# Weight loads dealt out anew over an attention and mixture-of-experts kernel on eight cores

## The chip, the cores and the metric

The kernel runs on the 8 cores of one Trainium2 chip, each core on its own 2048 tokens (with 8 tokens of context on either side) of a batch of 2 x 8192. Every core runs the same program, and no core waits for another. The metric is the device time of the slowest core in microseconds (us).

A core has TensorE (PE; its weight loads are PEld), VectorE (DVE), ScalarE (ACT), GpSimd (POOL) and SyncE (SP). SP and POOL issue all transfers here: SP on a hardware queue, POOL on a software queue, which alone can cast float32 to bfloat16 on the way and add into memory. Both queues are served by the same 16 DMA engines of the core.

## The reference, cut to what matters

```python
q = _ln(silu(x @ Wq).reshape(B, L, H, D), q_g, q_b)          # 16 heads of 64
kv = silu(x @ Wkv)
k = _ln(kv[..., :C].reshape(B, L, H, D), k_g, k_b)           # head norm of k
v = kv[..., C:]
wp = silu(x @ Wwin + bwin)                                   # width and sharpness
scores = stack([einsum('blhd,blhd->blh', q, k_pad[:, w:w+L]) for w in range(17)])
attn = softmax(scores * SCALE - (1 - soft_mask) * 10000)     # over 17 neighbours
x = layernorm(x + silu((attn-weighted v) @ Wout))
# feed-forward: 8 experts of width 512, the best 2 for each token, and a shared one of 1024
h = silu(x @ Wg[e]) * (x @ Wu[e]);  eo = h @ Wd[e]
out = sum over 2 experts of rw * eo + (silu(x @ Sg) * (x @ Su)) @ Sd
x = layernorm(x + out)
```

## The kernel before

The program is written out by hand for each engine: an engine runs its instructions in the order of the code, and semaphores order the engines. It has four stages.

**Attention steps.** A loop of NS = 27 steps `s` runs on every engine. Tokens are cut into 19 tiles of 112. In steps 0 to 19 each step projects two of the eight feature chunks of q and two of k (`proj`, L693) for a unit of 448 tokens, so that four steps make a unit. Tile `s-4` has its scores computed (L792), written by SP to HBM (`scdram<-sw`) and read back as a diagonal band (`band<-scdram`), tile `s-5` goes through the softmax on DVE (`softmax_a`, L1261 and on), is written to HBM zero-padded (`awdram`) and read back as `wide`, and tile `s-6` is transposed (L815) and multiplied by the values (L829). Values (L704) follow four steps and the output projection (L716) seven steps behind. DVE works in order: in step 5 it must finish the softmax of tile 0 before it copies out the next normed q (L1225), and TensorE's `normed` (L740) waits for that copy.

**Head norm of k.** Every fourth step the sums of a unit are read from PSUM (`unit_stats`, v_stp), POOL and ACT make the factors, and POOL leaves them in `kt`. SP writes `kt` to `ktdram` (116 partitions, 4 runs of 32 floats each, L540), then reads 17 shifted rows for each token as `rkb` (L506), and only then the band (L555). `stat_k` (L772, L775) takes columns 116*j to 116*j+115 of a chunk, so that table row 116*j+p comes from partition p.

**Weights.** All weights come as float32 and are cast by POOL's queue. WV, WO, WQ and WK lie in the last 64 KB of each partition; WQ and WK each hold 8 chunks. The shared expert's gate and up weights (`SGU`) later lie in the same 32 KB, so their loads begin in step 20, when the last projection is done. `precast` and `precast_down` are casts from HBM to HBM (`wgbdram`, `wdbdram`; 1 MB written each, 16 in all) for experts 3 to 7 and down weights 2 to 7; POOL issues one a step in steps 3 to 18. POOL's part of a step ends with `penalty_b`, which waits for `rkb`. The table `FILL` says how many of the 32 shared-expert pieces (`shared`, L896 and L906, 8 matmuls each) TensorE does at five places of a step: 24 in steps 21 to 26, and 8 after the steps.

**Experts and end.** After routing, 39 tiles of 128 tokens go through the experts (L1040): POOL gathers their rows (L2140), TensorE turns them (L1021), and POOL adds the weighted results into `x1dram` in two halves (L2158, DMA `x1dram<-yh,toks`), each waiting for the same half's addition before it. Beside tiles 18 to 24 POOL loads the shared down weights (`SD`, L2049), and near the end SP loads the shared hidden values (`hs`, L632). Last comes the shared down projection (L1134) with the second norm.

## Time and profile before

| what | value |
|---|---|
| median of 3 runs | 1023.49 us (1020.66 to 1027.7) |
| profiled execution, time | 1033.7 us |
| its span, slowest core | 1032.1 us (cores 1016.4 to 1032.1) |
| PE busy | 828.6 us, 80% |
| POOL's queue (q0) | 74.98 MB, 49.3% of 16 engines' span |
| SP's queue (q1) | 98.74 MB, 33.0% |
| HBM | 152.12 MB read, 82.66 MB written |

The profile is of one execution on core 0. Times count from the start of the span. A share of the DMA engines near or above 1 says that they always had work. The stages are the loads and steps 0 to 4 (0 to 86 us), the rest of the steps (to 627), routing (to 668), expert tiles (to about 970), and the end.

### The profile page before, as it was taken

How to read it: one execution, taken by the hardware profiler on the slowest of the kernel's cores; microseconds unless marked ns; L12 is line 12 of the kernel's file. 1: busy time of each engine (PE TensorE's matmuls, PEld its weight loads, DVE VectorE, ACT ScalarE, POOL GpSimd, SP SyncE). 2: the span in 40 equal slices, each digit the busy share in tenths (PEclk: the TensorE clock that was granted, in tenths of full speed). 3: DMA queues.
4: the chain of work that ended last, by engine and by line, in shares of the span. 5: the costliest groups of instructions: out<-in, count | busy, mean ns of one | idle time of the engine just before them, and what ended most of it. 6: DMA issues, size and time to landing. Idle time of an engine off the chain costs nothing.

```text
span 1032.1 us, 19339 instructions; the slowest of 8 cores (1016.4 to 1032.1 us)
## 1 busy us (share of the span) xinstructions
PE 828.6 (80%) x5783; PEld 448.0 (43%) x5783; DVE 439.1 (43%) x956; ACT 364.3 (35%) x602; POOL 348.3 (34%) x452
## 2 busy tenths in 40 slices
PE   0895097998989888973998998896999789967696
PEld 0552054565545555641544443442454344433242
DVE  2230255676656746763645425522333232312253
ACT  0243143654545554562422232121222222212165
POOL 5010123222333432252221022224675566634333
PEclk9999599898989987986999999998999999989898
DMA  9999979899887877548656289999888888988786
GB/s 168 156 165 164 128 153 171 142 185 176 167 180 163 194 170 185 173 125 199 150 116 135 66 154 206 288 289 238 125 133 153 153 127 133 128 163 157 171 287 244
DMA packets 85061, 174.96 MB, mean 170 GB/s; under 512 B 13732, under 2 KB 31780, under 8 KB 84708
## 3 DMA queue, kind: packets, MB, share of 16 engines
q0 software_dynamic: 38096, 74.98, 49.3%
q1 hardware_dynamic: 46868, 98.74, 33.0%
q8 instruction: 54, 0.88, 0.4%
q14 instruction: 43, 0.35, 0.2%
HBM read 152.12 MB, written 82.66 MB: 227 GB/s over the span
## 4 chain that ended last, share of the span: by engine, by line
DMA 37%; PE 34%; issue 11%; DVE 7%; POOL 6%; ACT 4%; DVEq 0%; POOLq 0%; SPq 0%; ACTq 0%
DMA x1dram<-yh,toks 19%; PE ps L693 7%; PE ps L1134 5%; DMA SGU<-Su 4%; PE ps L704 4%; DMA band<-scdram 3%; DMA scdram<-sw 3%; PE ps L896 3%; PE ps L716 3%; PE ps L906 3%; DMA ktdram<-kt 3%; ACT sw L1734 2%; DMA WK<-Wk 2%; POOL x1dram L2158 2%; PE ps L815 1%
## 5 line engine op out<-in xcount | busy, mean ns | idle before, releaser
L2158 POOL DMA_INDIRECT x1dram<-yh,toks x78 | 122.5, 1571 | 120.7 <-DMA x1dram<-yh,toks 88.5
L1040 PE MATMUL ps<-wall,xgT 128*128 x624 | 153.1, 390 | 4.1 <-DMA wall<-wgbdram 2.4
L1617 DVE TENSOR_SCALAR yh<-ps,probs 128x512 f32<-128x512 f32 x39 | 29.3, 751 | 166.6 <-DMA x1dram<-yh,toks 160.3
L1040 PE MATMUL ps<-wall,hTt 128*128 x312 | 76.6, 390 | 23.8 <-DVE yh L1617 14.0
L1040 PEld LDWEIGHTS ps<-wall,xgT 128*128 128x128 bf16 x624 | 59.7, 100 | 64.4 <-issue 12.1
L1874 ACT ACTIVATE yh<-ps,probs 128x512 f32<-128x512 f32 x39 | 26.8, 687 | 165.0 <-DMA x1dram<-yh,toks 82.7
L693 PE MATMUL ps<-XT,WQ 128*128 128x448 bf16 (+1 forms) x320 | 68.0, 363 | 20.3 <-DMA WK<-Wk 20.3
L1734 ACT COPY sw<-ps 112x512 f32<-112x512 f32 (+1 forms) x76 | 76.9, 1118 | 16.0 <-PE ps L792 10.8
L704 PE MATMUL ps<-WV,XT 128*128 128x512 bf16 x304 | 77.7, 404 | 3.4 <-ACT kr L1725 3.4
L896 PE MATMUL ps<-XT,SGU 128*128 128x512 bf16 x256 | 65.6, 402 | 15.2 <-DMA SGU<-Su 13.9
L2028 POOL TENSOR_SCALAR ust<-ust 128x1 f32<-128x1 f32 x16 | 4.5, 281 | 216.1 <-DVE ust L1331 216.1
L693 PE MATMUL ps<-XT,WK 128*128 128x464 bf16 (+1 forms) x320 | 72.3, 374 | 0.0
L1134 PE MATMUL ps<-SD,hs 128*128 128x512 bf16 x256 | 57.7, 389 | 9.2 <-DVE xs L1637 9.2
L906 PE MATMUL ps<-XT,SGU 128*128 128x512 bf16 x256 | 62.6, 389 | 0.2 <-issue 0.2
L1040 PEld LDWEIGHTS ps<-wall,hTt 128*128 128x128 bf16 x312 | 30.8, 99 | 68.5 <-issue 44.4
L716 PE MATMUL ps<-WO,XT 128*128 128x512 bf16 x256 | 60.2, 379 | 0.0
L1783 ACT ACTIVATE sil<-ps 128x512 f32<-128x512 f32 x32 | 19.0, 598 | 92.7 <-PE ps L896 85.0
L1361 DVE TENSOR_TENSOR hsb<-sil,ps 128x512 bf16<-128x512 f32 x32 | 21.8, 683 | 69.5 <-PE ps L906 65.0
L2140 POOL DMA_INDIRECT xg<-xbdram,toki x39 | 39.6, 1016 | 34.1 <-PE ps L1021 13.0
L1261 DVE TENSOR_TENSOR band<-band,rkb 112x272 f32<-112x272 f32 (+1 forms) x19 | 10.5, 553 | 95.0 <-DMA band<-scdram 95.0
L693 PEld LDWEIGHTS ps<-XT,WQ 128*128 128x128 bf16 x320 | 30.6, 105 | 45.2 <-issue 24.7
L815 PE MATMUL ps<-sb_ident,wide 112*128 112x112 bf16 (+1 forms) x304 | 26.7, 236 | 23.5 <-DVE att L1233 15.6
(232 smaller groups left out, 1464.6 us busy)
## 6 DMA issues: line engine op xcount, KB each, us to landing
scdram<-sw SPq DMA_DIRECT2D x36, 448.0 KB, 9.9
wall<-wgbdram SPq DMA_DIRECT2D x5, 2048.0 KB
xr<-x SPq DMA_DIRECT2D x16, 512.0 KB, 8.5
x1dram<-xr SPq DMA_DIRECT2D x16, 512.0 KB, 7.1
xs<-x1dram SPq DMA_DIRECT2D x16, 512.0 KB, 5.5
out<-xs SPq DMA_DIRECT2D x16, 512.0 KB, 3.7
wide<-awdram SPq DMA_DIRECT2D x18, 448.0 KB, 5.4
wdbdram<-Wd POOLq DMA_DIRECT2D x6, 1024.0 KB, 14.7
```

The costliest lines, as they stand in the source:

```text
L693: ins = pe.matmul(pP[use % 2][:, 0:w], W[:, 1024 * c + 128 * k:1024 * c + 128 * k + 128], xt(k, col, w), start=k == 0, stop=k == 7)
L704: ins = pe.matmul(pP[use % 2][:], xt(k, TQ * i, 128), WV[:, 1024 * k + 512 * gi:1024 * k + 512 * gi + 512], start=k == 0, stop=k == 7)
L716: ins = pe.matmul(pP[use % 2][:], xt(k, 128 * m, 128), WO[:, 1024 * k + 512 * gi:1024 * k + 512 * gi + 512], start=k == 0, stop=k == 7)
L815: ins = pe.transpose(pTb[:, TQ * t:TQ * t + n], view(wide[i % 2], 1024 * w + t, [[8, 128]], n), ident[0:n, 0:n])
L896: ins = pe.matmul(g[:], SGU[:, at + 128 * c:at + 128 * c + 128], xt(c, 512 * tb, 512), start=c == 0, stop=c == 7)
L906: ins = pe.matmul(u[:], SGU[:, at + 4096 + 128 * c: at + 4096 + 128 * c + 128], xt(c, 512 * tb, 512), start=c == 0, stop=c == 7)
L1040: ins = pe.matmul(out, lhsT, w.bitcast(BF16), start=first, stop=last)
L1134: ins = pe.matmul(b[z][:], hs[:, TOK * c + 128 * m: TOK * c + 128 * m + 128], SD[:, 1024 * c + 512 * z: 1024 * c + 512 * z + 512], start=c ...
L1617: v.tensor_scalar(yh[2 * (t % 2) + 1][:], dpair[1][:], probs[:, t:t + 1], None, ALU.mult).then_inc(v_y, 1)
L1734: ins = a.copy(view(sw[w], 4 * h, [[1, 4], [8, 128]], n), view(pS[h], 0, [[128, 4], [1, 128]], n))
L2140: q.indirect_dma_start(out=xg[t % 3][:], out_offset=None, in_=xb_dram, in_offset=bass.IndirectOffsetOnAxis(ap=toki[:, t:t + 1], axis=0)).t ...
L2158: q.indirect_dma_start(out=half_rows, out_offset=bass.IndirectOffsetOnAxis(ap=toks[z][:, t:t + 1], axis=0), in_=yh[2 * (t % 2) + z][:], in ...
```

## The change

- **One place.** WQ and WK become one tile `WQK` with the layout of `SGU` (`pair_at`): chunks 2j and 2j+1 of q and k lie where the same chunks of Sg and Su go. The loads of chunk pair j of Sg and Su are issued in step 17+j, after the last projection from that place. `FILL` now starts in step 20; it still holds 24 pieces.
- **Loads at the start.** The four zero fills (2 MB, from `wide`) wait for all of Wq and Wk. The xT pieces 2, 3 and 4 are issued by POOL in steps 4, 8 and 12, Wout in two halves in steps 5 and 6. Wv and Wout get runs of at most 4096.
- **Casts in HBM later.** `precast` moves to steps 7 to 16, `precast_down` to steps 20 to 23, and Sd is cast in HBM too (2 of 1 MB, step 24) and loaded by SP after tiles 17, 19, 21 and 23.
- **Table.** `stat_k` takes every fourth column, so that table row 4*p+j comes from partition p, and `ktdram` is written in one run of 512 B for each partition. The last unit has 4 times 68 rows in place of 116, 116 and 40.
- **Shared rows.** `hsdram` and `hs` are laid out by blocks of 512 tokens; the load back is in 4 KB runs in place of 1 KB.
- **Waits.** `attention_left` goes from ACT and comes later on DVE, after the second of the 8 last pieces.

```diff
-FILL = {21: (0, 0, 1, 1, 0), 22: (1, 1, 0, 1, 1), 23: (1, 1, 0, 1, 1),
-        24: (1, 1, 0, 1, 1), 25: (1, 1, 1, 1, 1), 26: (1, 1, 1, 1, 1)}
+FILL = {20: (0, 0, 1, 1, 0), 21: (0, 1, 1, 1, 0), 22: (1, 0, 1, 1, 0),
+        23: (1, 1, 0, 1, 1), 24: (1, 1, 0, 1, 1), 25: (1, 1, 0, 1, 1),
+        26: (1, 1, 0, 1, 1)}
+def pair_at(c, z):
+    return 8192 * (c // 4) + 4096 * z + 1024 * (c % 4)
...
+            sp.wait_ge(m_wqk[3], 32)
             for j in range(3):
                 sp.dma_start(out=aw_dram[j], in_=wide[0][:]).then_inc(m_zero, 16)
...
                     sp.dma_start(out=bass.AP(kt_dram[u].tensor, 0,
-                                             [[32, 116], [116 * 32, nj], [1, 32]]),
-                                 in_=view(kt[u % 2], 0, [[32, nj], [1, 32]], 116)
-                                 ).then_inc(m_kt[u % 2], 16)
+                                             [[128, 116], [1, 128]]),
+                                 in_=kt[u % 2][0:116, :]).then_inc(m_kt[u % 2], 16)
...
+            sp.wait_ge(p_dn, 16)
+            for z in range(4):
+                sp.wait_ge(p_gu, 18 + 2 * z)
+                sp.dma_start(out=SD[:, 2048 * z:2048 * z + 2048],
+                             in_=sdb_dram[:, 2048 * z:2048 * z + 2048]
+                             ).then_inc(m_sd, 16)
             def load_hidden(tb):
-                sp.dma_start(out=view(hs, 512 * tb, [[TOK, 8], [1, 512]]),
-                             in_=bass.AP(hs_dram.tensor, 512 * tb,
-                                         [[8 * TOK, 128], [TOK, 8], [1, 512]])
+                sp.dma_start(out=hs[:, 4096 * tb:4096 * tb + 4096],
+                             in_=hs_dram[:, 4096 * tb:4096 * tb + 4096],
+                             max_dma_last_dim=ROWB
                              ).then_inc(m_hl[tb], 16)
...
                     pe.matmul(pST[0:w, col:col + 4],
-                              kr[u % 2][:, 464 * c + 116 * j:464 * c + 116 * j + w],
+                              view(kr[u % 2], 464 * c + j, [[4, w]]),
                               selk[:], start=True, stop=True)
...
+                if s in (4, 8, 12):
+                    load_xT(s // 4 + 1)
+                if s in (5, 6):
+                    load_wo(s - 5)
+                if 7 <= s < 17:
+                    precast(s - 7)
+                if 17 <= s < 21:
+                    q.wait_ge(p_P, P_USE[("k", 2 * s - 1)] + 1)
+                    load_w(SGU, Sg_h, 0, s - 17)
+                    load_w(SGU, Su_h, 1, s - 17)
+                for n in {20: (0,), 21: (1, 2), 22: (3, 4), 23: (5,)}.get(s, ()):
+                    precast_down(n)
+                if s == 24:
+                    precast_shared(0)
+                    precast_shared(1)
...
-                if s == 20:
-                    q.wait_ge(p_P, P_USE[("k", 39)] + 1)
-                    for j in range(2):
-                        load_shared(0, j)
-                        load_shared(1, j)
-                if 21 <= s < 23:
-                    load_shared(0, s - 19)
-                    load_shared(1, s - 19)
```

In the rows below, a row is an instruction's line, its operation and its tiles. POOL at the start, from its first load on, before:

```order
5 L1919 DMA XT<-xT 128x8x464
6 L1925 DMA WQ<-Wq 128x2x1024
...
15 L1919 DMA XT<-xT 128x8x448
16 L1936 DMA WV<-Wv 128x8192
17 L1919 DMA XT<-xT 128x8x448
18 L1938 DMA WO<-Wout 128x8192
19 L1919 DMA XT<-xT 128x8x448
20 L1919 DMA XT<-xT 128x8x336
21 L2034 DMA wgbdram<-Wg 128x4x1024
22 L1994 TENSOR_TENSOR mst<-stc 112x64
```

and in the change, up to the first half of Wout in step 5:

```order
5 L1929 DMA XT<-xT 128x8x464
6 L1936 DMA WQK<-Wq 128x2x1024
...
15 L1929 DMA XT<-xT 128x8x448
16 L1952 DMA WV<-Wv 128x8x1024
17 L2006 TENSOR_TENSOR mst<-stc 112x64
...
23 L1929 DMA XT<-xT 128x8x448
24 L1961 TENSOR_SCALAR shp<-wpt 112x16
...
32 L1980 TENSOR_TENSOR pen<-pen,rkb 112x272
33 L1941 DMA WO<-Wout 128x4x1024
```

Behind Wv nothing stands in POOL's queue until the unit's statistics (`mst`) have been worked on; the third xT piece is issued just before the table of step 4, and Wout's first half behind the instruction that waits for `rkb`.

TensorE in step 20, before, from the scores to the output projection's first half:

```order
956 L792 MATMUL ps<-kr,qr 112x128 x16
957 L815 MATMUL ps<-sb_ident,wide 128x112 x16
958 L829 MATMUL ps<-att,vr 64x112 x16
959 L704 MATMUL ps<-WV,XT 128x512 x16
960 L848 MATMUL ps<-sb_ident,xhi 128x128 x8
961 L716 MATMUL ps<-WO,XT 128x512 x8
```

and in the change:

```order
972 L803 MATMUL ps<-kr,qr 112x128 x16
973 L826 MATMUL ps<-sb_ident,wide 128x112 x8
974 L907 MATMUL ps<-XT,SGU 128x512 x8
975 L917 MATMUL ps<-XT,SGU 128x512 x8
976 L826 MATMUL ps<-sb_ident,wide 128x112 x8
977 L840 MATMUL ps<-att,vr 64x112 x8
978 L907 MATMUL ps<-XT,SGU 128x512 x8
979 L917 MATMUL ps<-XT,SGU 128x512 x8
980 L840 MATMUL ps<-att,vr 64x112 x8
```

Two shared pieces (`SGU`) now stand between the transposes and the value products of step 20, where none stood.

## Rows read from the trace of the kernel before

**Rows 1.** the page: the span, and the DMA engines in 40 slices

```profile
span 1032.1 us, 19339 instructions; the slowest of 8 cores (1016.4 to 1032.1 us)
...
DMA  9999979899887877548656289999888888988786
```

**Rows 2.** the chain that ended last: start us, us, what

```profile
3.49 24.37 DMA WK<-Wk
...
81.72 21.46 DMA ktdram<-kt
103.72 15.68 DMA band<-scdram
...
130.10 2.92 PE ps L693 x8
...
621.70 10.64 DMA xbdram<-xhi
...
654.35 1.73 PE ps L896 x8
```

**Rows 3.** timeline of PE, step 5: start us, us, what [idle before]

```profile
127.72 0.53 PE L740 MATMUL ps<-sq,mb 128*128 128x448 bf16 x1 [30.45 <-DVE qr L1225]
```

**Rows 4.** DMA issues of the whole run: count, KB each, median us to landing

```profile
wdbdram<-Wd POOLq DMA_DIRECT2D x6, 1024.0 KB, 14.7
...
WV<-Wv POOLq DMA_DIRECT2D x1, 2048.0 KB, 60.8
WO<-Wout POOLq DMA_DIRECT2D x1, 2048.0 KB, 80.4
...
awdram<-wide SPq DMA_DIRECT2D x3, 512.0 KB, 16.8
```

**Rows 5.** waits of the whole run: us, times, longest

```profile
PE ps L896 <- DMA SGU<-Su: 13.9, 3, 11.4
```

**Rows 6.** windows: busy PE, PEld, DVE, ACT, POOL; granted clock, DMA share, GB/s

```profile
0.00:28.00 28.00, 1.41 (x6) 1.35 (x6) 5.58 (x24) 1.28 (x1) 12.91 (x21) 1.00 0.92 168
243.00:272.00 29.00, 25.44 (x192) 14.56 (x192) 19.47 (x41) 12.42 (x22) 9.70 (x17) 0.82 0.91 190
323.00:344.00 21.00, 20.07 (x192) 12.39 (x192) 14.18 (x29) 12.51 (x22) 6.74 (x10) 1.00 0.80 167
432.00:452.00 20.00, 16.34 (x173) 11.09 (x173) 15.13 (x33) 11.56 (x20) 8.43 (x15) 1.00 0.54 158
452.00:470.00 18.00, 12.87 (x111) 7.34 (x107) 8.24 (x15) 12.74 (x20) 4.95 (x8) 0.81 0.29 71
470.00:508.00 38.00, 22.55 (x157) 11.59 (x158) 17.91 (x33) 11.04 (x17) 13.59 (x20) 0.73 0.78 185
452.00:600.00 148.00, 116.69 (x765) 58.05 (x762) 72.90 (x166) 47.92 (x75) 31.57 (x47) 0.87 0.53 128
```

**Rows 7.** timeline of PE, step 8

```profile
178.99 0.67 PE L815 MATMUL ps<-sb_ident,wide 112*128 112x112 bf16 x8 [1.93 <-DMA wide<-awdram]
```

**Rows 8.** timeline of PE, the first expert tile

```profile
665.72 0.61 PE L1021 MATMUL ps<-sb_ident,xg 128*128 128x128 bf16 x8 [1.02 <-DMA xg<-xbdram,toki]
```

**Rows 9.** timeline of POOL: additions of the expert tiles, first half of a tile

```profile
754.58 1.57 POOL L2158 DMA_INDIRECT x1dram<-yh,toks  x1 [0.55 <-issue]
...
778.55 1.57 POOL L2158 DMA_INDIRECT x1dram<-yh,toks  x1 [0.48 <-issue]
...
795.20 1.58 POOL L2158 DMA_INDIRECT x1dram<-yh,toks  x1 [3.16 <-DMA x1dram<-yh,toks]
...
801.12 1.63 POOL L2158 DMA_INDIRECT x1dram<-yh,toks  x1 [0.31 <-issue]
...
861.51 1.58 POOL L2158 DMA_INDIRECT x1dram<-yh,toks  x1 [0.90 <-issue]
...
891.08 1.58 POOL L2158 DMA_INDIRECT x1dram<-yh,toks  x1 [0.60 <-issue]
...
949.88 1.57 POOL L2158 DMA_INDIRECT x1dram<-yh,toks  x1 [1.58 <-DMA x1dram<-yh,toks]
```

More of the change, by code:

```diff
@@ L1575, in prog_vector @@
             pick(1)
-            attention_left(v)
             for k in range(NFILL, 32):
@@ L1581, in prog_vector @@
                 if k == NFILL + 1:
+                    attention_left(v)
                     tiles_of_experts()
@@ L1841, in prog_scalar @@
             dpair = (pA, pST)
-            attention_left(a)
             for k in range(NFILL, 32):
```

86 lines of the change are left out of this document (36 added, 50 removed).

## The prediction

> **What bounds the kernel now.** Start with the page [rows 1]: a span of 1032.1 us with the DMA engines busy at nine tenths over most of the first eighth and again in slices 25 to 28 (619 to 722 us). An average names no bound, so the chain that ended last comes next, in order of time [rows 2]. It opens with 24.4 us until the first Wk piece is down. At 81.7 us comes the store of the head-norm table: 21.5 us, for 58 KB. Behind it the band load takes 15.7 us. Who pays is seen on TensorE: its `normed` waits 30.45 us once [rows 3], for DVE, which stands in order in the softmax of tile 0; and its shared pieces wait 13.9 us in three places for SGU, 11.4 us of it at once [rows 5]. The windows tell the rest [rows 6]: attention steps take 20 to 21 us when TensorE is busy throughout (323 to 344), and 29 us when a round trip through HBM comes late and the clock falls (243 to 272: mean 0.82). Step 21 takes 38 us (470 to 508). From 452 to 600 us the DMA engines are busy only 0.53 of the time. So: the start and steps 4 and 5 are bound by DMA, steps 8 to 20 by TensorE with late round trips, steps 21 to 23 by the SGU loads, the first expert tiles by DMA again, later tiles by the chain of additions at 6.0 us a tile (from 754.58 to 778.55 are four tiles [rows 9]).
>
> **Start: -7.5 us.** The zero fills take 16.8 us to land beside the first weights [rows 4]. They write 2 MB, where TensorE's first matmul, at 27.9 us, waits for 1.9 MB of xT, Wq and Wk. Over the first 28 us the engines move 168 GB/s [rows 6], so 2 MB is worth 12 us if it all goes ahead of the first Wk piece, and 0 if it all goes behind. The fills ran beside it, piece by piece, and were not quite done with it: a bit over half, 7.5, with the ends 0 and 12. From there to the table the chain stays with TensorE, so the later pieces come in time and the gain holds. The fills now lie beside xT's second piece and Wv. The bytes ahead of Wv's last are the same, so it lands near 70 us as before (60.8 us from its issue near 10 us [rows 4]); it is wanted in step 4, at whose end the table store stands, 81.7 - 7.5 = 74 us. That is tight, no more.
>
> **The first table: -31 us.** POOL's queue holds Wout before (80.4 us to landing, past 90 us), three xT pieces and a cast [rows 4], so store and band load run beside a full queue. Now it holds, at 74 us, the tail of the third xT piece only. Wout's first half stands behind `penalty_b`, which waits for `rkb`, and so can't collide. The table store comes to between almost nothing (its bytes alone) and 5.4 us (a quarter of 21.5 for a quarter of the runs): 4.5. The band load comes to about 5, a third of 15.7, as the scores' own store before it must land too. From the band (103.72 + 15.68 = 119.4) to `normed` (127.7) are 8.3 us of DVE's work [rows 2, 3], which stay. In the old frame `normed` can go at 81.7 + 4.5 + 5 + 8.3 = 99.5 us. TensorE arrives at 127.7 - 30.4 = 97.3, so 2 of 30.4 us stay: -28.4. After the stall eight matmuls of 464 columns take 2.92 us, where eight of 512 take 1.73 [rows 2]; two such groups and the small ones between come to 3 us more: -31. Ends: -15 (store and load at half their present length) and -34.
>
> The trace shows that the store's length doesn't follow its bytes: 58 KB took 21.5 us, while 2 MB of Wv took 60.8 [rows 2, 4]. The Trainium skill ("DMA: Bandwidth & Descriptors", on why a DMA increments its semaphore by 16) says that a transfer uses the largest number up to 16 that divides its slowest dimension: for 116 rows, 4 engines. By that rule 116 runs an engine become 29, and 21.5 us would become 5.4 even in a full queue; by bytes it would change nothing. The sum lies between.
>
> **Steps 6 and 7: -3 us.** They have less beside them (Wout, 1 MB a step into the core's memory, in place of casts and backlog). No row prices that but the late step, 29 - 21 = 8 us [rows 6]: between 0 and one such, a third of it taken.
>
> **Steps 8 to 19: +2 us.** One 1 MB cast or load a step in both versions; the two xT pieces at steps 8 and 12 are new, and so is the load of step 19, which had none (432 to 452: DMA 0.54, 20 us; with a cast 0.80, 21 us [rows 6]). That is 1 us for step 19 and 1 for the two pieces, as they are smaller than a cast: +2. Ends: one late step fewer (-8) and one more (+8).
>
> **Strided statistics: +3 us.** `stat_k` now loads every fourth column. The nearest row reads every eighth: 8 transposes with a 112-column load in 0.67 us [rows 7] against 8 of 128 unstrided columns in 0.61 us [rows 8]: 84 against 76 ns each. 8 ns for 320 loads is 2.6 us. Ends 0 and 6.
>
> The Trainium skill ("SBUF — State Buffer", the note on cachelines) holds that a stride of up to 8 bf16 elements is free. These rows disagree by 8 ns a load; by the page this term would be 0 and the time 3 us less.
>
> **Steps 20 to 26: -22 us.** The waits for SGU, 13.9 us, go [rows 5], since its last chunk is issued in step 20. The clock behind them (0.73 in step 21 [rows 6]) gives back 3 to 4 us. Two pieces (four groups of 1.73 us [rows 2], 7 us) move into step 20, where TensorE idles 5 us (12.9 of 18 busy [rows 6]): another 4 to 5. What is late next is the round trip of scores and band, as in every step. Against it stand the casts: from step 20 to 24 POOL's queue gets 8 MB of casts and 3 MB less of SGU. A cast took 14.7 us to land [rows 4], but in engine time the step with a cast held 0.80 x 21 = 16.8 us and the one without 0.54 x 20 = 10.8, so 6 us each [rows 6]. 5 MB more is 30 us of engine time in a stretch that has 0.47 x 148 = 70 us free. It fits, with backlog. Ends: -30, and -6 if each of the 8 casts costs its neighbours 2 us.
>
> **Routing: -1 us.** The last transfer that `attention_left` waits for, the rows into `xbdram`, lands at 621.70 + 10.64 = 632.3 us [rows 2]. DVE's picks of the experts end there too, so DVE loses nothing by the wait; only ACT's silu of the next piece comes late by it, and DVE takes that up. Ends 0 and -2, as the piece is one short operation.
>
> **Sd: -3 us.** From 801.12 to 861.51 eight tiles take 60.4 us, 12.4 above 6.0 each [rows 9]: four SD loads of 0.5 MB, 3.1 each. Just before, SP's one load of 1 MB of bf16 (down weights of expert 7, after tile 15) stretched two tiles to 16.7 us (778.55 to 795.20): 4.7 for 1 MB, 2.3 for half. 12.4 - 9.3 = 3. Ends 0 and -9 (POOL's four issues leave the chain, and half the source bytes go).
>
> **Shared rows: 0.** Seven tiles from 891.08 to 949.88 take 58.8 us, 16.8 above 42 [rows 9], for 4 MB: 4.2 a MB, no more than the 4.7 of the load in 4 KB runs. So longer runs needn't give anything. Ends 0 and -8.
>
> **Sum.** -7.5 - 31 - 3 + 2 + 3 - 22 - 1 - 3 = -62.5. On the profiled 1033.7 us that is 971.2. That execution lies 10.2 above the median of 1023.49, so the median forecast is 961.
>
> **Rivals.** (1) The casts come too late. By then steps 20 to 26 are bound by POOL's queue: load_gate_up(3) waits for all 18 casts, and experts 1 and 2 stand behind Sd's casts. For it: the slices from 619 us on are full already [rows 1], and the attention would end 22 us sooner. Against it: 70 us free before. Price: the gain of steps 20 to 26 is given back in the first tiles, 961 + 22 = 983. Chance 0.20. (2) The table isn't freed: Wv and the third xT piece still lie beside it, as Wv lands only some 4 us before the store. Half the stall stays, 15 us, with a low clock, 2 more: 978. Chance 0.12. (3) The zero fills were not what held the start, and the change there does nothing: 968. Chance 0.08. (4) Better: the late steps (29 us) vanish too, four of 8 us: 929. Chance 0.08. (5) Slower: scores, band and `wide` miss their step wherever a cast or load lies beside them, and TensorE's clock falls each time, 8 us a step. Before, 5 of the 15 steps 8 to 22 are such. The gain is gone when 8 of the other 10 join them; with all ten 961 + 80 = 1041. For it: doubled casts in steps 21 and 22, new loads in 17 to 20. Against it: steps with a cast beside them run in 21 us today. Chance 0.04. The forecast itself has 0.48, 950 to 972.
>
> **Range and chances.** The cases reach from 929 to 1041. Leaving out rival 5 and half of rival 4, with the tails of the unknown ends, gives 930 to 992. A measurement of this kernel tells about 1% (10 us) from no change. Faster by over 1% are all cases but rival 5 and an unforeseen clash: 0.92; within 1% 0.04; slower 0.04.
>
> **What would show it.** First L693 matmul at 20 to 21 us; table store under 6 us and a wait of L740's successor under 5 us; no wait for SGU; step 21 near 22 us; the eight tiles beside SD at under 7.2 us each; those beside `hs` unchanged. It is wrong if steps 20 to 24 grow past 25 us each, or if the first tiles wait for `wall`.

## Result, and the profile after

The changed kernel takes 992.9 us (median; three executions, 992.15 to 992.93) against 1023.6 us for the kernel before in the same comparison: ratio 0.9695, 95% interval 0.9653 to 0.9737. A fourth execution, of 1022.43 us, had one die at a lower clock and is left out of that ratio. So the change is faster by 31 us, where 62.5 were forecast.

The page of the changed kernel, slowest core: the line of the span, and the DMA engines in 40 slices.

```profile
span 991.3 us, 19373 instructions; the slowest of 8 cores (968.1 to 991.3 us)
...
DMA  9987688877897657899987999999889878897686
```

The stretch from step 20 to SP's first load of expert gate and up weights covers about slices 18 to 24 in both kernels. Before (452 to 627 us) they held 4, 8, 6, 5, 6, 2 and 8 tenths [rows 1]; now (422 to 595 us) they hold 9, 9, 9, 8, 7, 9 and 9. That is the first place to look.

The chain that ended last in the changed kernel, in order of time (start us, us, what):

```profile
3.49 18.20 DMA WQK<-Wk
...
76.74 3.59 DMA ktdram<-kt
80.86 2.41 DMA band<-scdram
...
151.78 11.61 DMA ktdram<-kt
163.92 6.90 DMA band<-scdram
...
436.34 10.48 DMA ktdram<-kt
447.34 5.17 DMA band<-scdram
...
626.09 15.76 DMA hsdram<-hsb
```

The first rows answer to [rows 2]: the first Wk piece is down 6.2 us earlier, the first table's store takes 3.59 us and not 21.46, the band behind it 2.41 and not 15.68. But the store of the second table, at 151.78 us, takes 11.61 us, and that of the last one, at 436.34, takes 10.48. At 626.09 a store of the shared rows, 15.76 us, has come into the chain of routing.

Windows of the changed kernel, columns as in [rows 6]. They are the first matmul's wait, steps 8 and 9, steps 20, 21 and 22, and the whole stretch from step 20 to SP's first load of expert gate and up weights:

```profile
0.00:22.00 22.00, 1.48 (x7) 1.45 (x8) 5.91 (x24) 1.28 (x1) 9.28 (x16) 1.00 0.89 127
139.00:201.00 62.00, 47.73 (x350) 27.36 (x349) 30.22 (x58) 25.32 (x45) 16.95 (x29) 0.83 0.85 166
422.00:452.00 30.00, 21.70 (x163) 11.23 (x161) 11.60 (x23) 14.55 (x23) 11.08 (x19) 0.90 0.85 147
452.00:484.00 32.00, 22.91 (x156) 11.45 (x157) 17.93 (x34) 12.38 (x19) 9.05 (x16) 0.87 1.00 196
484.00:516.00 32.00, 25.52 (x162) 12.01 (x161) 15.24 (x29) 9.58 (x15) 4.44 (x6) 0.87 0.92 166
422.00:595.00 173.00, 139.16 (x915) 68.59 (x913) 83.02 (x187) 57.12 (x89) 37.69 (x59) 0.93 0.93 170
```

Steps 20 to 22 take 30 to 32 us each with the DMA engines at 0.85 to 1.00; 20 and 21 were forecast near 20 and 22, and steps of over 25 us here were the sign by which the prediction was to be known as wrong. Nobody waits for SGU there, but for something new, as the waits of the whole run and TensorE's timeline (start us, us, what, idle before) show:

```profile
PE ps L917 <- DVE lgall L1363: 21.2, 3, 10.7
```

```profile
91.99 0.53 PE L751 MATMUL ps<-sq,mb 128*128 128x448 bf16 x1 [5.42 <-DVE qr L1236]
...
456.73 3.38 PE L917 MATMUL ps<-XT,SGU 128*128 128x512 bf16 x8 [10.72 <-DVE lgall L1363]
...
483.71 3.54 PE L917 MATMUL ps<-XT,SGU 128*128 128x512 bf16 x8 [4.37 <-DVE lgall L1363]
```

TensorE's shared gate and up piece (L917) stands idle behind DVE's `logits`, which stands in DVE's order behind the softmax, which waits for the band. It is the same late round trip at one remove. The first row of the timeline answers to [rows 3]: `normed` in step 5 waits 5.42 us, where it waited 30.45.

DMA issues of the changed kernel (count, KB each, median us to landing):

```profile
wdbdram<-Wd POOLq DMA_DIRECT2D x6, 1024.0 KB, 20.8
...
wall<-Wu POOLq DMA_DIRECT2D x3, 1024.0 KB, 23.0
...
WV<-Wv POOLq DMA_DIRECT2D x1, 2048.0 KB, 58.6
WO<-Wout POOLq DMA_DIRECT2D x2, 1024.0 KB, 11.8
...
awdram<-wide SPq DMA_DIRECT2D x3, 512.0 KB, 12.4
```

Wout lands in 11.8 us a half, where the whole took 80.4 [rows 4]; the casts of down weights take 20.8 us where they took 14.7.

POOL's additions in the expert tiles, answering to [rows 9]:

```profile
761.03 1.57 POOL L2166 DMA_INDIRECT x1dram<-yh,toks  x1 [0.91 <-DMA x1dram<-yh,toks]
...
816.74 1.57 POOL L2166 DMA_INDIRECT x1dram<-yh,toks  x1 [1.07 <-DMA x1dram<-yh,toks]
...
859.78 1.57 POOL L2166 DMA_INDIRECT x1dram<-yh,toks  x1 [0.60 <-issue]
...
913.52 1.55 POOL L2166 DMA_INDIRECT x1dram<-yh,toks  x1 [3.23 <-issue]
```

The eight tiles beside the loads of Sd (from 761.03) take 55.7 us, 60.4 before. The seven beside the loads of hs (from 859.78) take 53.7, 58.8 before.

**Where the time went, over all cores.** A single core's trace varies by some 10 us, so the stages are averaged over the eight cores. The borders are instructions that every core has: SP's issues of the scores' stores (step 4 has the first), its first load of expert gate and up weights (here: the load), POOL's first and last additions. Times in us, in the profiled executions; "s8" is step 8's start. The last five rows come from other chips, on which the mean span of the kernel before was 1011.3 us (Wout early), 1022.0 (the next three) and 1015.4 (the last); for the other experiments it was 1015.2. The chip of the first two rows is not on record.

```
kernel                     s8   s8-9  s10-19 s20-21 s22-load  to 1st add.  tiles  tail  mean span
before                  175.7   48.4   222.1   55.2   119.4       54.1     280.7  68.1    1023.6
changed                 139.8   54.6   219.9   57.4   110.8       57.3     269.1  68.5     977.4
 change of each         -35.9   +6.2    -2.2   +2.2    -8.6       +3.2     -11.6  +0.4     -46.2
no late casts           139.6   54.0   222.1   46.4   102.7       54.9     271.9  68.0     959.5
logits first            139.5   53.7   220.5   57.3   108.2       58.6     270.8  68.1     976.7
casts in steps 7 to 12  144.7   68.1   252.7   46.8   103.0       56.2     273.3  68.1    1013.1
old places of pieces    140.4   53.4   217.7   57.0   118.7       53.9     272.4  68.3     981.7
xT in steps 10 and 14   138.9   44.7   226.2   57.4   113.4       58.3     270.8  68.0     977.6
zero fills at once      142.1   54.5   218.7   58.0   112.5       58.1     272.4  67.7     984.0
old table               138.9   53.6   220.9   57.5   112.4       58.6     271.5  67.8     981.3
Sd by POOL              139.0   54.1   217.7   58.6   114.0       56.9     278.6  68.3     987.2
Wout early              148.4   53.7   221.3   57.3   111.0       57.3     271.2  68.4     988.5
old rows                140.0   53.6   222.0   58.2   113.2       60.1     275.5  68.2     990.8
one cast a step         140.6   46.4   223.2   51.2   103.3       83.3     268.8  68.0     984.8
casts last              139.4   54.2   222.1   47.6   103.0      132.3     260.0  68.1    1026.6
logits first, old table 138.0   55.4   221.0   58.6   109.1       61.5     271.7  67.8     983.2
```

The table also shows how far a stage strays by itself. Kernels whose edit doesn't touch it take 217.7 to 222.1 us in steps 10 to 19, 225.5 to 229.1 from step 20 to the first addition, and 269.1 to 273.3 in the tiles. Smaller differences in these stages say nothing.

The profiled pair differs by 46.2 us in the mean of the cores, by 40.8 in the slowest core and by 31 in the timed medians. Two things lie between. The profiled execution of the kernel before was a long one: its time was 1033.7 us against a median of 1023.6, and its mean span 1023.6 against 1016.1 over 40 other executions (on four chips). And the changed kernel's slowest core lies further above the mean of its cores (13.9 us, 8.5 before). By means over many executions (979.8 us for the changed kernel, three executions) the gain is 36 us. No row tells in which stage the profiled execution of before lost its 8 us.

### The profile page after: what moved, and what is told of

It is laid out like the page before. It is cut to its first block, busy times and chain, and to the rows that moved or that the text cites. A ratio compares the mean times of both kernels' runs of the same rounds, so it can differ in the third digit from the quotient of the medians.

```text
span 991.3 us, 19373 instructions; the slowest of 8 cores (968.1 to 991.3 us)
## 1 busy us (share of the span) xinstructions
PE 829.9 (84%) x5799; PEld 457.7 (46%) x5799; DVE 439.2 (44%) x956; ACT 364.7 (37%) x602; POOL 345.3 (35%) x451
## 4 chain that ended last, share of the span: by engine, by line
PE 40%; DMA 35%; issue 9%; DVE 8%; ACT 5%; POOL 2%; DVEq 1%; SPq 0%; POOLq 0%; ACTq 0%
DMA x1dram<-yh,toks 20%; PE ps L704 8%; PE ps L1146 5%; DMA scdram<-sw 4%; PE ps L727 4%; DMA band<-scdram 4%; PE ps L1051 4%; PE ps L715 4%; PE ps L917 3%; DMA ktdram<-kt 3%; ACT sw L1745 3%; PE ps L907 2%; DMA WQK<-Wk 2%; DMA hsdram<-hsb 2%; PE ps L826 1%
## 5 line engine op out<-in xcount | busy, mean ns | idle before, releaser
L704 PE MATMUL ps<-XT,WQK 128*128 128x448 bf16 (+3 forms) x640 | 139.4, 367 | 14.1 <-DMA WQK<-Wk 14.1
L1051 PE MATMUL ps<-wall,xgT 128*128 x624 | 150.1, 384 | 1.0 <-issue 1.0
L704 PEld LDWEIGHTS ps<-XT,WQK 128*128 128x128 bf16 x640 | 62.2, 104 | 65.3 <-issue 24.2
L917 PE MATMUL ps<-XT,SGU 128*128 128x512 bf16 x256 | 65.3, 401 | 21.4 <-DVE lgall L1363 21.2
L1745 ACT COPY sw<-ps 112x512 f32<-112x512 f32 (+1 forms) x76 | 76.9, 1119 | 15.5 <-PE ps L803 15.2
L715 PE MATMUL ps<-WV,XT 128*128 128x512 bf16 x304 | 73.6, 388 | 2.8 <-ACT kr L1736 2.8
L907 PE MATMUL ps<-XT,SGU 128*128 128x512 bf16 x256 | 62.5, 388 | 1.4 <-ACT sil L1794 1.4
L2148 POOL DMA_INDIRECT xg<-xbdram,toki x39 | 39.4, 1010 | 35.9 <-PE ps L1032 15.3
L917 PEld LDWEIGHTS ps<-XT,SGU 128*128 128x128 bf16 x256 | 25.7, 102 | 55.4 <-issue 28.3
L1618 DVE TENSOR_TENSOR hb<-sg,ps 128x512 bf16<-128x512 f32 x39 | 26.7, 684 | 47.5 <-PE ps L1051 47.4
L1867 ACT ACTIVATE sg<-ps 128x512 f32<-128x512 f32 x39 | 23.3, 596 | 62.9 <-PE ps L1051 62.9
L1736 ACT ACTIVATE vr<-ps 128x512 bf16<-128x512 f32 x38 | 22.7, 596 | 64.2 <-PE ps L715 64.2
## 6 DMA issues: line engine op xcount, KB each, us to landing
wdbdram<-Wd POOLq DMA_DIRECT2D x6, 1024.0 KB, 20.8
```

Source lines behind the costliest of these rows:

```text
L704: ins = pe.matmul(pP[use % 2][:, 0:w], WQK[:, at + 128 * k:at + 128 * k + 128], xt(k, col, w), start=k == 0, stop=k == 7)
L715: ins = pe.matmul(pP[use % 2][:], xt(k, TQ * i, 128), WV[:, 1024 * k + 512 * gi:1024 * k + 512 * gi + 512], start=k == 0, stop=k == 7)
L907: ins = pe.matmul(g[:], SGU[:, at + 128 * c:at + 128 * c + 128], xt(c, 512 * tb, 512), start=c == 0, stop=c == 7)
L917: ins = pe.matmul(u[:], SGU[:, at + 4096 + 128 * c: at + 4096 + 128 * c + 128], xt(c, 512 * tb, 512), start=c == 0, stop=c == 7)
L1051: ins = pe.matmul(out, lhsT, w.bitcast(BF16), start=first, stop=last)
L1745: ins = a.copy(view(sw[w], 4 * h, [[1, 4], [8, 128]], n), view(pS[h], 0, [[128, 4], [1, 128]], n))
```

## Theories

Theory A: the casts that were moved into steps 20 to 24 cost what the step order there should have gained. The DMA engines' free time isn't free for a step whose path goes through HBM twice, and the casts need more of it than was counted. Rivals: the pieces that moved into step 20 and the order of DVE (logits behind softmax) hold these steps, whatever the casts do; or steps 8 and 9, where an xT piece and a cast meet the table's store, are the loss. For the parts that gained, the question is which edit did it.

## Experiments

**1. Without the late casts.** The eight casts in steps 20 to 24 are left out, and SP's wait for them ahead of its first load with them. Down weights of experts 2 to 7 and of the shared expert are then read, at the same sizes and times, from gate weights that have been cast, so the output is not the reference's.

```diff
-for n in {20: (0,), 21: (1, 2), 22: (3, 4), 23: (5,)}.get(s, ()):
+for n in ():
     precast_down(n)
-if s == 24:
-    precast_shared(0)
-    precast_shared(1)
```

> The changed kernel without its eight casts of steps 20 to 24 (six of Wd, two of Sd). It leaves them out: the down weights of experts 2 to 7 and of the shared expert are then read from cast gate weights, so the output isn't the reference's. Theory A (these casts stretch the round trips through HBM of steps 20 to 23, table, scores and band, and that ate the gain): steps 20, 21 and 22, 30, 32 and 32 us in the changed kernel, come down to 20 to 23 each, the table store of step 20 from 10.5 to under 4 us, and the whole to about 965 us. Theory B (the time is lost because the second half of a shared piece stands behind DVE's logits, which stand behind the softmax, whatever the casts do): steps 20 to 22 stay at 27 us or more, the whole at 980 or more.

Measured: 970.2 us, ratio 0.9431 (0.9379 to 0.9482): 27 us faster than the changed kernel by the ratios, 20 by the mean spans (960.1 against 979.8). Windows of this kernel (core 7; the changed kernel's above are of core 4), two of them at the times at which the changed kernel's steps 21 and 22 stand above, the third from its step 20 to its first load of gate and up weights:

```profile
452.00:484.00 32.00, 31.68 (x235) 16.24 (x233) 22.86 (x43) 13.79 (x22) 9.83 (x14) 1.00 0.39 113
484.00:516.00 32.00, 27.26 (x191) 13.93 (x190) 18.17 (x44) 8.98 (x14) 3.40 (x5) 0.95 0.47 116
420.00:571.00 151.00, 134.88 (x943) 68.33 (x940) 83.88 (x188) 59.38 (x92) 33.98 (x54) 0.99 0.59 145
```

TensorE is at its full clock in the first and busy for 31.7 of 32 us, where the changed kernel has 22.9. Theory A holds, with the time 5 us above its figure. The wait that went with the casts held nothing: in the changed kernel the last of the eight had landed 21 to 28 us before SP's first load, on every core. What the casts do to the round trips is seen in the small transfers themselves, from issue to landing in steps 20 to 22, mean of the eight cores, in us:

| kernel | scores' store | rkb | band | probabilities' store | wide | together |
|---|---|---|---|---|---|---|
| before | 5.6 | 3.9 | 3.9 | 2.4 | 5.4 | 21.2 |
| changed | 13.1 | 7.7 | 6.6 | 10.0 | 5.9 | 43.3 |
| no late casts | 4.9 | 3.0 | 3.7 | 2.3 | 5.1 | 19.1 |

The store of step 20's table goes the same way: 2.3 us before, 5.9 in the changed kernel (10.48 on its slowest core), 2.0 here.

The third row of the windows prices a cast: the engines are busy for 0.59 x 151 = 89 us here and for 0.93 x 173 = 161 us with the casts, 72 us for eight or 9 each, against the 6 of the prediction. Over all cores it is 86.3 against 158.9 us. Of these 72.6 us 63.7 are on POOL's queue, 8 a cast; the other 8.9 are on SP's, which moves the same bytes (14 MB) in packets that take 106 ns in place of 88. The stage table says where the path paid: 11.0 us in steps 20 and 21, 8.1 behind them, 2.4 in routing.

**2. Logits first.** From step 20 on, DVE computes the logits ahead of the next tile's softmax.

```diff
+first = s >= 20
+if first and turn_of(s - 1) is not None:
+    logits(turn_of(s - 1))
 if i5 is not None:
     softmax_a(i5)
-if turn_of(s - 1) is not None:
+if not first and turn_of(s - 1) is not None:
     logits(turn_of(s - 1))
```

> The changed kernel with DVE's logits ahead of the softmax in steps 20 and later, so that TensorE's shared pieces don't wait for the band. Theory A: the 21 us that TensorE waits for the logits in three places turn into waits of the same steps for the band or the scores, since the late round trips still set the step; gain 0 to 6 us. Theory B: the waits go, and with them 15 to 20 us: about 975 us.

Measured: 992.3 us, ratio 0.9611 (0.9537 to 0.9685), an interval that overlaps the changed kernel's. Steps 20 and 21 take 57.3 us (57.4): the wait for `logits` was a symptom, as theory A of this run said. The five small transfers of steps 20 to 22 still take 43.8 us together, and TensorE's transposes now wait for `wide` (10.0 us in two places in the changed kernel):

```profile
PE ps L826 <- DMA wide<-awdram: 18.5, 5, 10.2
```

**3. The down casts early.** The six casts of down weights move into steps 7 to 12, beside the casts of gate and up weights.

```diff
-for n in {20: (0,), 21: (1, 2), 22: (3, 4), 23: (5,)}.get(s, ()):
+for n in ((s - 7,) if 7 <= s < 13 else ()):
     precast_down(n)
```

> The changed kernel with the six casts of Wd issued in steps 7 to 12, as a second cast in each, in place of steps 20 to 23; Sd's stay in step 24. Theory A: steps 20 to 22 fall to about 21 to 24 us (20 to 25 us gained), but steps 7 to 12 now have two casts each and pay some of it back, 2 to 5 us a step where the table is written (8 and 12), 1 to 2 elsewhere: 10 to 15 us back, the whole 980 to 985. Theory B: steps 20 to 22 stay near 27 or more, the whole above 995.

Measured: 1026.1 us, ratio 0.9972 (0.9926 to 1.0017); the whole gain is gone. Windows of steps 9 and 12 of this kernel:

```profile
184.00:216.00 32.00, 24.39 (x191) 14.05 (x192) 16.46 (x31) 12.15 (x20) 10.45 (x14) 0.79 1.05 169
276.00:313.00 37.00, 24.50 (x192) 13.97 (x192) 15.65 (x30) 15.75 (x27) 13.43 (x22) 0.87 0.96 158
```

Steps 20 to the load win 18.4 us, and steps 7 to 19 lose 4.9 + 13.5 + 32.8 = 51, or 8.5 a cast, where 10 to 15 in all were expected. In steps 8 and 9 the five small transfers take 42.4 us together, 29.0 in the changed kernel. A second cast a step is what a step doesn't bear: the engines are full, and 192 matmuls take 32 or 37 us in place of 21 [rows 6].

**4. Old places of the shared pieces.** The shared expert's gate and up pieces are spread over steps 21 to 26 as before, not from step 20 on.

```diff
-FILL = {20: (0, 0, 1, 1, 0), 21: (0, 1, 1, 1, 0), 22: (1, 0, 1, 1, 0),
-        23: (1, 1, 0, 1, 1), 24: (1, 1, 0, 1, 1), 25: (1, 1, 0, 1, 1),
-        26: (1, 1, 0, 1, 1)}
+FILL = {21: (0, 0, 1, 1, 0), 22: (1, 1, 0, 1, 1), 23: (1, 1, 0, 1, 1),
+        24: (1, 1, 0, 1, 1), 25: (1, 1, 1, 1, 1), 26: (1, 1, 1, 1, 1)}
```

> The changed kernel with the table of fills as before (24 shared pieces in steps 21 to 26, none in step 20). If the earlier fills gave what the prediction says (two pieces into TensorE's idle time of step 20), this is 4 to 6 us slower than the changed kernel, 998. If step 20 is bound by the late table and band, the pieces cost nothing wherever they stand in steps 20 to 23, and this lies within 3 us of the changed kernel.

Measured: 994.6 us, ratio 0.9668 (0.9611 to 0.9726), no difference that can be told. From step 20 to the first addition it takes 229.6 us against 225.5, which kernels that leave this stretch alone nearly reach (229.1), so the 4 to 6 us that were expected of the pieces in step 20 are neither shown nor ruled out. The stages shift: the stretch from step 22 to the load is 7.9 us longer, the next 3.4 shorter, 53.9 us as in the kernel before (54.1). This also accounts for routing's +3.2 us, since the border between the two stages is a load in SP's queue, and how much is left behind it depends on where the pieces stand.

**5. xT's last pieces out of the table steps.**

```diff
-if s in (4, 8, 12):
-    load_xT(s // 4 + 1)
+if s in (4, 10, 14):
+    load_xT({4: 2, 10: 3, 14: 4}[s])
```

> The changed kernel with the third and fourth pieces of xT issued in steps 10 and 14 and no longer in the two steps that also build a table (8 and 12). Theory A (what a table step meets beside it on the DMA engines decides: the piece and the cast in step 8 make the table's store take 11.6 us and the band copy come late): steps 8 and 9 together fall from 61.3 to near 47 us and the time by 9 to 14 us, to about 982. Theory B (any second load in a step costs up to 8 us, wherever it is): steps 8 and 9 fall by 8 to 14 us, steps 10 and 14 grow by 4 to 8 each, and the time changes by less than 5.

Measured: 992.0 us, ratio 0.9678 (0.963 to 0.9725). Steps 8 and 9 fall by 9.9 us, and steps 10 to 19, which hold one piece more, grow by 6.3. The store of the table that took 11.61 us has this row in the chain of this kernel:

```profile
148.76 4.58 DMA ktdram<-kt
153.86 3.08 DMA band<-scdram
```

In the mean of the cores that store falls from 11.1 to 4.0 us. So the piece beside the table did lengthen it, and it costs nearly as much beside another step that has a cast: theory B of this run.

**6. Zero fills at once,** as before the change.

```diff
-sp.wait_ge(m_wqk[3], 32)
 for j in range(3):
```

The edit takes out this wait and nothing else of the first loads.

> The changed kernel with the zero fills and the other first loads issued at once, as before the change. The prediction's start term: WK lands 6 to 7.5 us later, everything behind it follows, and the time is 6 to 7.5 us longer. Rival (the start is hidden again by a later wait): the first L704 matmul comes later by as much, but the time is within 2 us.

Measured: 994.1 us, ratio 0.967 (0.9626 to 0.9715). In the mean of the cores TensorE's first matmul of q and k starts at 23.9 us, against 21.9 in the changed kernel and 27.5 before. Step 4 starts 2.4 us later than in the changed kernel and step 8 2.3, and the mean span over the timed executions is 982.7 against 979.8 us. The fills' part of the start is 2 to 3 us, not 7.5. The other 3.6 us of the first matmul belong to other edits of the first loads. They are not Wout's: with Wout early (run 8) the matmul still starts at 21.9 us. Which edit it is stays open.

**7. The table's old layout,** with unstrided loads for the statistics (the long edit, cut):

```diff
-return [(j, 116 if u < 4 else 68) for j in range(4)]
+return [(j, 116) for j in range(4)] if u < 4 else [(0, 116), (1, 116), (2, 40)]
...
-view(s2k[n % 2], j, [[4, w]])
+s2k[n % 2][:, 116 * j:116 * j + w]
...
-sp.dma_start(out=bass.AP(kt_dram[u].tensor, 0,
-                         [[128, 116], [1, 128]]),
-             in_=kt[u % 2][0:116, :]).then_inc(m_kt[u % 2], 16)
+sp.dma_start(out=bass.AP(kt_dram[u].tensor, 0,
+                         [[32, 116], [116 * 32, nj], [1, 32]]),
+             in_=view(kt[u % 2], 0, [[32, nj], [1, 32]], 116)
+             ).then_inc(m_kt[u % 2], 16)
```

> The changed kernel with the table's old layout and unstrided statistics, all else changed. If the strided weight loads cost what steps 0 to 3 show (10.08 us a step against 9.64), the 0.44 us a step comes back, 9 us over 20 steps at most, and the tables' stores, 3.6, 11.6 and 10.5 us with the new layout, show what the 512 B runs are worth. Theory A (runs matter most): the first store takes 5 us or more longer than 3.6 and the two later ones over 15, and the time is within 5 us or longer. Theory B (emptier queues freed the first store, not the runs): the stores stay within 2 us and the time falls by 5 to 9 us.

Measured: 991.4 us, ratio 0.9654 (0.9605 to 0.9704). The first table's store and band in this kernel's chain:

```profile
76.34 3.46 DMA ktdram<-kt
80.33 2.55 DMA band<-scdram
...
153.26 13.04 DMA ktdram<-kt
```

With runs of a quarter of the length the first store takes about as long as with 512 B runs. In the mean of the cores it is 3.7 against 3.0 us (22.5 before), and the second 10.9 against 11.1. So theory B holds for the stores: the longer runs are worth less than 1 us here, and what freed the store is what no longer stands beside it. Its time, 5 to 9 us less, did not come: 4 us by the ratios, whose intervals overlap, and none by the mean spans (980.9 against 979.8). Of the strided statistics, 2.2 us show in steps 0 to 3 (step 4 starts at 65.3 us, not 67.5), and 0.9 of it is left at step 8. The weight loads themselves are slower by more, as the rows of the kernel before and of the changed kernel show (ns: least, median, most):

```profile
L772 PEld LDWEIGHTS ps<-selk,kr x152: 95/133/223, 38.8 to 443.2; 128*116 128x116 bf16 x144, 128*40 128x40 bf16 x8
L783 PEld LDWEIGHTS ps<-selk,kr x160: 138/203/222, 32.1 to 413.4; 128*116 128x116 bf16 x128, 128*68 128x68 bf16 x32
```

In the kernel with the old table the median is 133 ns again. 70 ns more for each of 16 loads is 1.1 us a step; 2.2 us over four steps is about half of that, and the rest does not show in the steps.

**8. Wout early.** Both halves go back into POOL's queue behind Wv.

```diff
 q.dma_start(out=WV[:], in_=Wv_h, max_dma_last_dim=ROWB).then_inc(m_wv, 16)
+load_wo(0)
+load_wo(1)
...
-if s in (5, 6):
-    load_wo(s - 5)
```

> The changed kernel with both halves of Wout back in POOL's queue right behind Wv, as before the change, and no longer in steps 5 and 6. Theory A (an emptier queue at the time of the table's store, and not its longer runs or the later fills, is what gave the first stage its 36 us): the first table store takes 15 us or more in place of 3.6, the band copy of step 4 over 10 us, step 8 starts 20 to 35 us later, and the time is longer by that. Rival (the whole of the move of weights and pieces counts, and Wout alone is a small part): step 8 starts within 10 us of the changed kernel's.

Measured: 999.9 us, ratio 0.981 (0.9744 to 0.9876), 12 us slower than the change by the ratios, 7 by the medians. In this kernel's chain:

```profile
76.76 9.50 DMA ktdram<-kt
86.79 5.98 DMA band<-scdram
```

Step 8 starts 8.6 us later, within the 10 us of the rival; theory A wanted 20 or more, and a store of 15. Wout is a quarter of the first stage's 36 us. What lies beside the store does lengthen it (9.8 us in the mean of the cores, 3.0 in the changed kernel), but Wout alone is the smaller part. The rest lies with what else left that queue, the later xT pieces and the cast, or with the old layout in a fuller queue; this was not split further.

**9. Sd by POOL,** with a cast, beside tiles 18 to 24 as before, and no casts of Sd in step 24 (the two casts and SP's four loads are taken out, POOL's four issues are back).

```diff
-if s == 24:
-    precast_shared(0)
-    precast_shared(1)
...
-for z in range(4):
-    sp.wait_ge(p_gu, 18 + 2 * z)
-    sp.dma_start(out=SD[:, 2048 * z:2048 * z + 2048],
-                 in_=sdb_dram[:, 2048 * z:2048 * z + 2048]
-                 ).then_inc(m_sd, 16)
```

> The changed kernel with Sd loaded with a cast by POOL beside tiles 18 to 24 as before, and no Sd casts in step 24. The prediction's Sd term: +3 us in the tiles (0 to 9). Rival (the two Sd casts that are still on the engines when routing begins are what lengthened routing to the first addition from 54.1 to 59.5 us): that stretch shrinks by 4 to 5 us, the tiles grow by 3 to 9, and the time is within 3 us.

Measured: 1000.9 us, ratio 0.9736 (0.9692 to 0.9781). The tiles take 278.6 us against about 271 in the kernels that leave them alone. The difference lies in the eight tiles in which POOL loads Sd (from the 17th first-half addition to the 25th): 61.3 us in the mean of the cores, 60.6 before, and 53.6 to 54.6 in all the others. So the Sd edit gives 7 to 8 us, where 3 were forecast. The whole is 4 us slower by the ratios, whose intervals overlap, and 6.5 by the mean spans (986.4). The time to the first addition (56.9 us) is unchanged, so the rival is out.

**10. The shared rows' old layout** (1 KB runs, tile by tile; the stores and TensorE's reads of `hs` are changed to match, not shown):

```diff
-sp.dma_start(out=hs[:, 4096 * tb:4096 * tb + 4096],
-             in_=hs_dram[:, 4096 * tb:4096 * tb + 4096],
-             max_dma_last_dim=ROWB
+sp.dma_start(out=view(hs, 512 * tb, [[TOK, 8], [1, 512]]),
+             in_=bass.AP(hs_dram.tensor, 512 * tb,
+                         [[8 * TOK, 128], [TOK, 8], [1, 512]])
```

> The changed kernel with the shared rows' old layout in HBM (tile by tile, 1 KB runs), all else changed. The prediction's shared-rows term is 0 with up to 8 us to gain from the 4 KB runs: as the final tiles' loads of hs lie behind the others, the time is within 3 us. Rival (part of the 11.6 us by which the tiles became shorter comes from the 4 KB runs; the Sd kernel gave back about 8 of them): the tiles grow by 3 to 8 us and so does the time.

Measured: 998.5 us, ratio 0.968 (0.9597 to 0.9762), within the changed kernel's interval. The tiles take 275.5 us, 4 to 5 more than in the others, on a chip on which everything is 0.7% longer (2 us of them). The seven tiles from the 30th first-half addition to the 37th, beside which `hs` is loaded, take 58.2 us here and 57.8 before, against 54.8 and 55.2 in the two other kernels run on this chip (runs 11 and 12) and 52.9 to 55.9 elsewhere. So about 3 us of the tiles' gain are the 4 KB runs, where 0 were forecast; the ratio can't confirm it.

**11. One cast a step,** in steps 20 to 25, with logits first, xT in steps 10 and 14, and SP's wait for the casts moved from its first load of gate and up weights to the first load that reads them. Only the casts' places are shown:

```diff
-for n in {20: (0,), 21: (1, 2), 22: (3, 4), 23: (5,)}.get(s, ()):
+for n in ((s - 20,) if 20 <= s < 26 else ()):
     precast_down(n)
```

> The changed kernel with one cast of a down weight in each of steps 20 to 25 (not one, two, two, one in 20 to 23), the wait for them moved to the first load that reads them, the logits ahead of the softmax from step 20 on, and xT's last pieces in steps 10 and 14. Theory A (two casts a step is what makes steps 20 to 22 long, by position): the stretch from step 20 to the first shared load falls from 168 to near 155 us and the time by 8 to 14, to about 982. Theory B (the casts' volume is paid wherever it lies, since from step 24 on the DMA engines are full): the time is within 4 us of the changed kernel.

Measured: 1001.0 us, ratio 0.9722 (0.962 to 0.9825). Steps 20 and 21 take 51.2 us and the stretch behind them 103.3 (102.7 without casts): 154.5 together, as theory A said. But 26 us come back before the first addition (83.3 against 57.3), and the time is 3 us above the changed kernel's by the ratios, as theory B said.

**12. The down casts last,** all six in steps 24 and 25, with SP's wait for them moved as in run 11 (not shown).

```diff
-for n in {20: (0,), 21: (1, 2), 22: (3, 4), 23: (5,)}.get(s, ()):
+for n in {24: (0, 1, 2), 25: (3, 4, 5)}.get(s, ()):
     precast_down(n)
```

> The changed kernel with all six down casts in steps 24 and 25, where no score's round trip through HBM is left beside them, and the wait for them moved to the first load that reads them. Theory A (position): steps 20 to 22 fall to the 46 us of the kernel without casts, the stretch behind them grows by less, and the time falls by 4 to 10. Theory B (volume): what steps 20 to 22 win, 11 us, comes back behind them and in routing, and the time is the same or up to 8 us longer, as the loads of experts 0 to 2 queue behind the casts.

Measured: 1034.8 us, ratio 1.0015 (0.9975 to 1.0054). Steps 20 and 21 take 47.6 us, the stretch behind them 103.0, the one to the first addition 132.3. DMA issues of this kernel, and the waits from 565 to 700 us:

```profile
wdbdram<-Wd POOLq DMA_DIRECT2D x6, 1024.0 KB, 78.0
...
wall<-Wu POOLq DMA_DIRECT2D x3, 1024.0 KB, 97.1
```

```profile
POOL xg L2148 <- PE ps L1032: 87.6, 2, 86.5
...
PE ps L1032 <- DMA xg<-xbdram,toki: 79.7, 1, 79.7
```

TensorE's first transposes of the experts' rows wait 79.7 us for a gather on POOL's queue. It stands behind the casts and the loads of experts 0 to 2, which take up to 97 us to land (23.0 in the changed kernel). So what steps 20 to the load win, 17.6 us, comes back as 75 us before the first addition, of which the tiles give 9 back: the way of theory B, but 33 us by the ratios in place of up to 8. The same volume costs more here than in steps 20 to 23, as the gather stands behind it in POOL's queue.

**13. Logits first and the old table together.**

> The changed kernel with the two edits whose medians came out lowest without leaving work out: the logits ahead of the softmax from step 20 on, and the table's old layout with unstrided statistics (0.4 us a step less in the first steps). If both effects are real, the ratio is near 0.960, against 0.9695 for the change (8 to 10 us faster); if they are noise between chips and executions, it is between 0.965 and 0.972.

Measured: 993.6 us, ratio 0.9648 (0.9595 to 0.97). The ratio lies at the edge of the 0.965 that was to mean noise, its interval also holds the 0.960 of two real effects, and the mean span is 980.3 us, 979.8 for the change. So no gain over the change is shown, and no version that computes everything beat the changed kernel by more than its interval.

## Why the prediction was wrong

The direction was right and the size was off by half; the time lies 0.9 us above the top of the range. The terms beside the stage table:

- **Start and first stage** (-7.5 - 31 - 3 = -41.5): -35.9. TensorE's first matmul of q and k came at 21.93 us (forecast 20 to 21; it is the row below). The store came to 3.59 us (forecast 4.5) and the band to 2.41 (5), and TensorE's wait fell to 5.42 us, so rival 2 is out. In the mean of the cores the first matmul is 5.6 us earlier, but step 4 starts only 3.0 earlier: the gain of the start was to hold up to the table, and the strided statistics take 2.2 of it on the way. 2 to 3 us of it are the fills'. So rival 3 is out too, but the fills were over-sized.

```profile
21.93 2.40 PE L704 MATMUL ps<-XT,WQK 128*128 128x448 bf16 x6 [14.10 <-DMA WQK<-Wk]
```

  The reason given for the store, a quarter of the runs, was wrong: with the old runs it takes 3.46 us in the same emptier queue, and of what was in the queue beside it Wout accounts for a quarter of the stage's gain (run 8); the rest was not split. The rule of the Trainium skill ("DMA: Bandwidth & Descriptors", on why a DMA increments its semaphore by 16), by which the 116 rows go to 4 engines, was taken to give 5.4 us even beside a full queue; the trace does not agree, with 11.61 and 9.50 us for the long runs where other transfers lie beside them.
- **Steps 8 to 19** (+2): +4.0. The xT piece in step 8 is a second load in a step with a cast: the ends of the term, one late step more or fewer, were the right size.
- **Strided statistics** (+3): 2.2 us in the first four steps, nothing to be seen in the time. The price was read from matmul rows of transposes, 8 ns a load, and not from rows of weight loads: the load itself takes 203 ns in place of 133. Only about half of that reached the first steps, and almost none the time, which the sum did not foresee either. The Trainium skill's note on cachelines ("SBUF — State Buffer"), by which a stride of up to 8 bf16 is free, would have had nothing; the loads, with a stride of 4, don't agree with it.
- **Steps 20 to 26** (-22): -6.4, and this is the step that failed, at "It fits, with backlog". The wait for SGU went as forecast, and the kernel without late casts shows what the new order of these steps was worth: 174.6 to 149.1 us, -25.5. The casts took 19 of these back, and 2 more in routing. Two things were wrong in the sum. The first is a size: a cast is worth 9 us of engine time, not 6. But that alone would not have changed the answer. These are windows of the kernel before, from step 20 to the load, and its last part:

```profile
452.00:627.00 175.00, 141.43 (x911) 70.08 (x907) 80.93 (x181) 56.12 (x88) 35.42 (x52) 0.89 0.61 134
600.00:627.00 27.00, 24.74 (x148) 12.03 (x146) 8.03 (x15) 8.20 (x13) 3.86 (x6) 1.00 1.05 168
```

  The window that was read, 452 to 600 us, stops where a full stretch begins, but over the whole 0.39 x 175 = 68 us are free, as good as the 70 of the sum. 5 MB more at 9 us a MB are 45 us, which still fit. What failed is the step from there to the time: busy share isn't room. A step sends scores, probabilities and bands through HBM one after the other, and each of those small transfers waits longer the fuller the engines are: five of them took 43.3 us in place of 19.1 (run 1). The lower end of the term, 2 us a cast or -6, was what came; rival 5 had the mechanism, with a chance of 0.04. Rival 1 had nearly the price (22 us), but by another way: the load was to wait for the casts in POOL's queue, and it did not, as they had landed 21 us or more before it. Its queue shows in routing when the casts go later (runs 11 and 12).
- **Routing** (-1): +3.2, of which the no-casts kernel takes back 2.4, and the one with the pieces' old places 3.4 (run 4). A store of the shared rows ended the wait on this core.
- **Sd and shared rows** (-3, 0): -11.6 in the tiles. Sd alone is 7 to 8, near its end of -9: that POOL's four issues leave the chain of additions was given as a bound and was the likelier value. The longer runs are about 3 (run 10).
- **Rivals 4 and 5.** The late steps didn't vanish (steps 8 to 19 are no shorter), and they didn't come wherever a load lies beside a step either: steps 10 to 19, with one cast or load each but for the xT piece in step 12, still take 22.0 us each. The mechanism of rival 5 is real where there are two (step 8, steps 20 to 22, and run 3, where it takes all of the gain).
- **From the profile to the median.** The sum was made on an execution 10 us above its median and taken off the median whole. The stages of the pair sum to -46.2, the timed means to -36, the medians to -31. That the terms of a long execution hold whole at the median was assumed, and no row bore it out.

The missing 31 us add up as follows: 15.6 in steps 20 to 26; 4.6 up to step 20, strided statistics included (forecast -36.5, came -31.9); 4.2 in routing; 0.4 in the tail; less the 8.6 that the tiles gave more; and 15.2 between the profiled pair and the timed medians (10 the long execution, 5 the slowest core against the mean).

## What to carry to other kernels

Before work is put into a stretch with "free" DMA time, ask what in it goes through HBM on the path: there, one transfer of 1 MB more in a step that already had one cost about as much as it occupies the engines (8.5 us a cast in run 3, 6 to 10 us an xT piece in run 5), though the average share left room. Ask also which queue must have emptied at the end of the stretch (here POOL's, for the gather), since it hands everything on (runs 11 and 12). And when one execution is profiled 1% above the median, a gain worked from it may hold that 1%: here 10 of the 46 us did not come in the medians.

## What the runs showed of the hardware

A cast of 1 MB in HBM cost 9 us of the 16 engines' time (72.6 us for eight, in the mean of the cores): 8 on its own queue, and 1 because the packets of the other queue took 106 ns in place of 88. The length of a store of 58 KB followed what lay beside it and hardly its runs: 22.5, 9.8 and 3.0 us in the mean of the cores (kernel before, Wout early, changed), 18.6 beside two casts and an xT piece (run 3, second table), and 3.7 with runs of a quarter in the emptier queue. A weight load of 116 columns with a stride of 4 took 203 ns in the median, without one 133. The same kernel had mean spans of 1011.3, 1015.2, 1015.4 and 1022.0 us on four chips, up to 1% apart; only ratios on one chip compare.
